# Loading the feed-forward weights of a chunk with two transfers in place of one

### What is the reference?

```python
HID = int(DIM * 4 * 2 / 3)          # 2730
h = shift_token(x)
h = (h - mu) / jnp.sqrt(var + 1e-05) * lg + lb
h = h @ w1 + b1                     # (n, 1024) @ (1024, 2 * HID)
a, g = jnp.split(h, 2, axis=-1)
h = a * jax.nn.gelu(g, approximate=False)
x = x + h @ w2 + b2                 # (n, HID) @ (HID, 1024)
```

### What was edited?

In `p3`, the full chunks' weights are loaded with one transfer for each half (`a` and `g`), 256 KB each, as the last chunk's already were; the keys and the semaphore are the same ones.

```diff
-                if wd == 128:
-                    src = self.scr_w1[l, 2 * cpi:2 * cpi + 2].rearrange(
-                        "g p m -> p g m")
-                    dst = W1X[:, sl * 2048:(sl + 1) * 2048].rearrange(
-                        "p (g m) -> p g m", g=2)
-                else:
-                    src = None
-                if src is not None:
-                    em("sync", lambda e, src=src, dst=dst: e.dma_start(out=dst, in_=src),
-                       reads=[f"SW1_{l}_{2 * cpi}", f"SW1_{l}_{2 * cpi + 1}"],
-                       writes=[f"W1X{sl}"], dma=True, dmasem=f"w1a{sl}", tag=tk + f"ad{cpi}")
-                else:
-                    for g in range(2):
+                for g in range(2):
+                    if wd == 128:
+                        gsrc = self.scr_w1[l, 2 * cpi + g]
+                        gdst = W1X[:, sl * 2048 + g * 1024: sl * 2048 + (g + 1) * 1024]
+                    else:
                         gsrc = self.scr_w1[l, 2 * cpi + g].rearrange(
                             "p (dc m) -> p dc m", m=128)[:, :, 0:wd]
                         gdst = W1X[:, sl * 2048 + g * 1024: sl * 2048 + (g + 1) * 1024].rearrange(
                             "p (dc m) -> p dc m", m=128)[:, :, 0:wd]
-                        em("sync", lambda e, gsrc=gsrc, gdst=gdst: e.dma_start(out=gdst, in_=gsrc),
-                           reads=[f"SW1_{l}_{2 * cpi + g}"],
-                           writes=[f"W1X{sl}"], dma=True, dmasem=f"w1a{sl}", tag=tk + f"ad{cpi}_{g}")
+                    em("sync", lambda e, gsrc=gsrc, gdst=gdst: e.dma_start(out=gdst, in_=gsrc),
+                       reads=[f"SW1_{l}_{2 * cpi + g}"],
+                       writes=[f"W1X{sl}"], dma=True, dmasem=f"w1a{sl}", tag=tk + f"ad{cpi}_{g}")
```

### What did one profiled run look like?

How to read it: one execution, slowest core, us unless ns; L and a number is a source line. 1 busy time by engine, 2 the same in 40 slices (tenths; PEclk the granted TensorE clock), 3 DMA queues, 4 the chain that set the end, 5 groups by cost and what they waited for, 6 DMA issues and landing times.

```text
span 6085.0 us, 58804 instructions; the slowest of 8 cores (6061.5 to 6085.0 us)
## 1 busy us (share of the span) xinstructions
PE 4376.2 (72%) x16456; PEld 1668.1 (27%) x16456; DVE 1837.5 (30%) x3633; ACT 1621.5 (27%) x3046; POOL 267.9 (4%) x446
## 2 busy tenths in 40 slices
PE   5676466666666888788886666666777777778777
PEld 2220122222221333333332222222123333233313
DVE  0326333334332222222214344333222222221261
ACT  3343233333333111111112333333421111111134
POOL 3220000000000000000000000000000000000000
PEclk9768566666667988898896666666788888888875
DMA  9992411111100333333331111110023333333302
GB/s 164 106 93 32 150 35 35 35 39 40 38 26 16 112 110 111 105 113 109 110 113 47 38 35 41 36 35 27 11 83 113 114 107 114 106 120 114 108 12 111
DMA packets 355014, 466.26 MB, mean 77 GB/s; under 512 B 167464, under 2 KB 186168, under 8 KB 352880
## 3 DMA queue, kind: packets, MB, share of 16 engines
q1 hardware_dynamic: 171904, 279.62, 14.5%
q0 software_dynamic: 133520, 93.39, 10.5%
q10 hardware_dynamic: 49280, 89.48, 4.9%
HBM read 471.40 MB, written 75.55 MB: 90 GB/s over the span
## 4 chain that ended last, share of the span: by engine, by line
PE 51%; DVE 15%; DMA 14%; ACT 9%; issue 9%; DVEq 1%; ACTq 0%; POOL 0%; SPq 0%; POOLq 0%
PE pb L360 10%; DMA sb_W1X<-scr_w 8%; PE pb L344 7%; PE pb L352 7%; PE pb L328 5%; PE pb L1008 5%; PE pb L312 4%; PE pb L544 2%; PE pb L336 2%; ACT sb_H L1203 2%; DMA sb_VWB<-scr_v 2%; DVE sb_TMP L1199 1%; DVE sb_TMP L1196 1%; ACT sb_AEX L1015 1%; PE pb L1061 1%
## 5 line engine op out<-in xcount | busy, mean ns | idle before, releaser
L344 PE MATMUL pb<-sb_H,sb_W1X 128*128 128x512 bf16 (+1 forms) x2816 | 1121.2, 398 | 487.3 <-ACT sb_H L1203 349.1
L352 PE MATMUL pb<-sb_H,sb_W1X 128*128 128x512 bf16 (+1 forms) x2816 | 1125.5, 400 | 0.0
L360 PE MATMUL pb<-sb_U,sb_W2B 128*128 128x512 bf16 (+1 forms) x2816 | 626.6, 385 | 33.9 <-DVE sb_U L1254 32.2
L1254 DVE SCALAR_TENSOR_TENSOR sb_U<-pb,sb_CP,sb_GEL 128x512 bf16<-128x512 f32 x352 | 264.1, 750 | 1166.3 <-ACT sb_GEL L1248 832.2
L1015 ACT ACTIVATE sb_AEX<-pb,sb_RNKT 128x128 bf16<-128x128 f32 (+1 forms) x960 | 492.8, 527 | 435.3 <-PE pb L1008 422.1
L344 PEld LDWEIGHTS pb<-sb_H,sb_W1X 128*128 128x128 bf16 (+1 forms) x2816 | 282.1, 100 | 988.9 <-issue 740.4
L1248 ACT ACTIVATE sb_GEL<-pb,sb_CP 128x512 f32<-128x512 f32 x352 | 241.9, 687 | 1164.3 <-PE pb L352 1160.8
L1008 PE MATMUL pb<-sb_Q2B,sb_K2B 64*128 64x128 bf16 (+1 forms) x960 | 400.6, 444 | 161.7 <-ACT sb_AEX L1015 160.8
L328 PE MATMUL pb<-sb_AEX,sb_VL 128*65 128x128 bf16 x2400 | 427.1, 310 | 99.9 <-DVE sb_AEX L1020 50.7
L312 PE MATMUL pb<-sb_HT,sb_QKVB 128*128 128x512 bf16 x1024 | 307.3, 457 | 139.3 <-DMA sb_QKVB<-scr_qkv 59.5
L360 PEld LDWEIGHTS pb<-sb_U,sb_W2B 128*128 128x128 bf16 (+1 forms) x2816 | 275.0, 99 | 385.5 <-issue 74.7
(11 more groups left out here) (147 smaller groups left out, 3637.1 us busy)
## 6 DMA issues: line engine op xcount, KB each, us to landing
sb_W1X<-scr_w SPq DMA_DIRECT2D x336, 512.0 KB, 3.5
sb_W2B<-scr_w ACTq DMA_DIRECT2D x336, 256.0 KB, 2.6
sb_QKVB<-scr_qkv SPq DMA_DIRECT2D x128, 256.0 KB, 2.6
scr_w<-w POOLq DMA_DIRECT2D x126, 256.0 KB, 35.5
sb_xstage<-x SPq DMA_DIRECT2D x32, 512.0 KB, 8.9
scr_x<-sb_XT SPq DMA_DIRECT2D x8, 2048.0 KB, 26.6
sb_VWB<-scr_v SPq DMA_DIRECT2D x128, 128.0 KB, 2.1
sb_WOSB<-scr_wo POOLq DMA_DIRECT2D x64, 256.0 KB, 3.3
```

Of the source, the lines that this page charges most:

```text
L344: last = e.matmul(out, lhsT, rhs, start=start, stop=stop)
L352: last = e.matmul(out, lhsT, rhs, start=start, stop=stop)
L360: last = e.matmul(out, lhsT, rhs, start=start, stop=stop)
L1254: e.scalar_tensor_tensor(out=dst, in0=PB[ab][0:wd, 0:512], scalar=self.cp(f"b1a{l}_{cpi}", wd), in1=gel[0:wd, :], op0=ALU.add, op1=ALU.mult),
```

### How long did it take before?

| what | value |
|---|---|
| time, two runs | 6092.97 and 6354.47 us, median 6223.72 |
| time of the profiled execution | 6086.68 us |
| its span on the slowest core | 6085.0 us |
| spans of the 8 cores | 6061.5 to 6085.0 us |
| TensorE matmul, busy | 4376.2 us (72%) |
| VectorE, busy | 1837.5 us (30%) |
| ScalarE, busy | 1621.5 us (27%) |
| mean granted TensorE clock | 0.768 of full speed |
| W1X loads | 336 of 512 KB, median 3.5 us from issue to landing |
| W1X loads in the chain that ended last | 8% of the span |
| L344 and L352, the chunk matmuls | 2816 each, 1121.2 and 1125.5 us busy |

### Faster or slower?

Slower: a run takes 3.8% more time than it did.

The kernel with two transfers takes 6322.28 us (median of 11 runs, 6309.94 to 6569.07) against 6188.35 us (median of 10, 6082.79 to 6354.47); the ratio is 1.038, 95% interval 1.0348 to 1.0411. It is slower. In the profiled executions the span grew from 6085.0 to 6315.8 us, by 230.8 us.

What follows compares the result with a forecast made beforehand. The prediction took the kernel, where the change acts, to be bound by a loop through the two W1X buffers. It added 374 us for pairs and 146 for the clock, 520 on 6090, giving 6610 us, range 6430 to 6820.

Steps and rivals of the forecast that it cites:

- The kernel gets slower, by the second transfer's wait for the first: W1X loads: both transfers write the same key, so the second waits for the first to land; chance of slower 0.95.
- A pair of chunks takes 2.46 us more: Loop through two W1X buffers: a pair goes from 7.39 to 9.85 us, 374 us over 152 pairs.
- The stretch chosen: Steady stretch from 2151.60 to 2158.99: two chunks in 7.39 us, 3.69 load and wake-up, 3.70 matmuls and release.
- Two transfers in series take 6.15 us from release to matmul: W1X loads of full chunks: priced like each tile's last chunk, 2.85 and 2.99 us one after the other.
- TensorE stands still for about 3 us in each pair: TensorE before W1X matmuls: the gap was claimed to grow to about 3 us.
- the granted clock falls after 60% of these stops: TensorE after the gaps: clock loss of 1.6 us in 60% of 152 gaps, 146 us more.
- two stops of the kernel before: TensorE gaps used as evidence: clock fell to 0.57 for 3.80 us in one tile, stayed at 1.00 in another.
- The row that it named for the second: Profile row cited for the tile where the granted clock stayed at 1.00 after the gap.
- The pair's cost arises 152 times: Chunks 2 to 20 of 16 tiles: 152 pairs, 374 us in all.
- The way to the other side: W1X loads: half-size transfers land sooner, half clock hides shorter waits; about 6180 us, within 2%, chance 0.04.

### Why was the prediction wrong in size and right in kind?

The forecast was 6610 us, 520 more than before; measured were 6309.94 us at the lowest, 227 more. The main cause of the measured outcome is the wait that the change put between the two transfers of a chunk. Both declare a write of the same half of `W1X`, so the helper makes SyncE wait for the first to land before it issues the second; and with only two buffers the time from the release of a buffer to the next matmul on it goes straight into the length of a pair of chunks, one on each buffer. The mean pair grew from 7.82 to 9.36 us, each tile's chunks by 14.45 us, and 16 tiles make 231 us of a span that grew by 230.8 us. With the same two transfers of 256 KB but a key and a semaphore of its own for each half, so that the second didn't wait, the kernel took 5972.42 us at its lowest against 6088.27 for the kernel before. There both transfers had landed 3.56 us after the first went out, against 5.32 with the wait and 3.71 for the one transfer of 512 KB: the splitting itself costs nothing here. With the wait kept and a third buffer it took 5931.74 us, and with a third buffer and one transfer 5893.09 us: once the loop is no longer closed over two buffers, the wait costs 39 us at most.

Point by point:

- The kernel gets slower, by the second transfer's wait for the first: right. The trace after shows 352 waits of SyncE for W1X loads, 831.0 us, and each pair of transfers end to end.
- A pair of chunks takes 2.46 us more (9.85 less 7.39): mis-sized; it measured 1.54 us (9.36 less 7.82). One part lay in the base. The stretch chosen showed a load of 3.45 us and a pair of 7.39 us; over the whole stage the 336 loads averaged 3.71 us and the pair 7.82 us. 0.43 us too little in 152 pairs is 65 us of forecast loss that the kernel before had already paid.
- Two transfers in series take 6.15 us from release to matmul, as the last chunk's do: the wrong stand-in. Those transfers fetch 42 of each 128 columns, in many short pieces, and took 2.85 and 2.99 us. The full halves are contiguous rows; in after, 336 such pairs took 5.32 us on average from the first's issue to the second's landing, and 5.43 us from release to matmul in the stretch shown above. The page before had the better stand-in in plain sight: other 256 KB loads, W2B and QKVB, at 2.6 us. The pair of chunks was 9.36 us, not 9.85: 0.49 us in 152 pairs, 75 us.
- TensorE stands still for about 3 us in each pair, and the granted clock falls after 60% of these stops, 146 us: this step failed. The idle time of a pair, about 2.2 us in the stretch (9.13 less two chunks of 3.45), is not one stop, as both buffers' loads come late: it is divided between the two chunks. TensorE's timeline of after, with the idle time in brackets:

```profile
2150.14 0.38 PE L344 MATMUL pb<-sb_H,sb_W1X 128*128 128x512 bf16 x1 [1.63 <-DMA sb_W1X<-scr_w]
2154.21 0.38 PE L344 MATMUL pb<-sb_H,sb_W1X 128*128 128x512 bf16 x1 [0.45 <-DMA sb_W1X<-scr_w]
2159.27 0.38 PE L344 MATMUL pb<-sb_H,sb_W1X 128*128 128x512 bf16 x1 [1.45 <-DMA sb_W1X<-scr_w]
2163.42 0.38 PE L344 MATMUL pb<-sb_H,sb_W1X 128*128 128x512 bf16 x1 [0.54 <-DMA sb_W1X<-scr_w]
```

  After stops of this length the full clock stayed. The window over nearly nine pairs of after, and one behind the last chunk's load (us, busy and count of each engine, granted clock, DMA share, GB/s):

```profile
2140.00:2220.00 80.00, 62.09 (x276) 26.86 (x277) 13.13 (x18) 11.88 (x18) 0.00 (x0) 1.00 0.38 113
2225.00:2230.00 5.00, 4.87 (x15) 2.05 (x16) 0.00 (x0) 0.00 (x0) 0.00 (x0) 0.66 0.17 57
```

  The granted clock is 1.00 (2.4 GHz) throughout the first, and falls only after the last, longer load of the tile (2.87 and 3.24 us). Counted over the chunks of all 16 tiles on core 7, where a fall is a granted clock under 0.97 in the 3 us behind the stop:

| TensorE idle in front of a W1X matmul | before: stops, falls | after: stops, falls |
|---|---|---|
| 1 to 2 us | 30, 0 | 125, 1 |
| 2 us and more | 16, 11 | 29, 19 |

  Nine falls more, where 60% of 152 pairs would be 91; at the 1.6 us that the forecast put on each they cost 14 us, a tenth of the term, and they are within the 9.36 us pair. The busy time agrees: 16.7 us more, with 72 more matmuls of over 500 ns (542 against 470). The forecast had looked at two stops of the kernel before, one with a fall and one without. The row that it named for the second ends at 2044.00, before the next matmul at 2045.13; the one behind it shows that the reading holds:

```profile
2044.00:2048.00 4.00, 2.87 (x14) 1.46 (x15) 0.23 (x1) 0.00 (x0) 0.00 (x0) 1.00 0.39 128
```

  So the share was fair for a stop of 3 us; it was the stop that didn't come.
- The pair's cost arises 152 times: right, 16 tiles of 9.5 pairs. Of the 520 us forecast, 65 were too much by the base, 75 by the serial load and 146 by the clock; 234 remain, against 231 measured.
- The way to the other side, that smaller transfers land sooner and the half clock hides them: its first half was true (2.6 us against 3.5), its second wasn't, since nearly the whole stage runs at the full clock (granted 0.97 before and 0.96 after, mean between the first and the last GELU of the tiles).

The Trainium skill, page "DMA: Bandwidth & Descriptors", section "Anatomy of one DMA — SWDGE (gpsimd) path", puts a fixed 2.0 us on a transfer and bytes over 436 GB/s beside it, measured on GpSimd's path. By that an estimate for 256 KB is 2.6 us and for 512 KB 3.2 us, so two in series 5.2, 2.0 more than one. The traces of this case, on SyncE's queue, show 2.6 and 3.5 us as medians from issue to landing: the first agrees, the second is longer, and the difference measured over the 336 full loads was 5.32 less 3.71, 1.6 us.

### What carries over to other kernels?

Here splitting a load was free while the pieces were in flight together, and cost 1.6 us a load when a shared key ordered them. Before splitting, see what each piece's wait is on, and give pieces of one buffer their own key; here the semaphore was made their own as well, and no run has one without the other. Where the length of a load shows up in full in the period of the loop, count the buffers: here a third one hid nearly all of even the serial load (0.9714 of the kernel before). Then look at the queue: waiting for its own transfers, SyncE's needed 3.45 us for a chunk, as long as TensorE, and had nothing to spare.

For a forecast, price a term by the mean over the stage and by transfers of the same shape, not by the one clean stretch and the nearest odd-shaped example. Where an effect hangs on the length of a stop, work out first how the idle time is divided among the stops, and then count the effect by length over the whole trace: the one of the kernel before already held 30 stops of 1 to 2 us with no fall of the clock, and 16 longer ones with 11.

### What did the runs show of the hardware that was not expected?

- Landing time grows much less than size here: 128 KB on 64 partitions took 2.5 us (median; other loads of 128 KB, VWB, 2.1), 256 KB on 128 partitions 2.6, 512 KB 3.5. In a chain of transfers their number counts for more than their bytes.
- Two transfers of 256 KB sent 0.47 us apart had both landed 3.56 us after the first went out, a little sooner than one of 512 KB with the same bytes (3.71 us; means of 336).
- A queue that waits for its own transfers becomes a resource: with four in series it took 8.45 us for a chunk and set the time alone, with no matmul left in that stretch of the chain; with two in series and three buffers it needed 3.45 us for a chunk, as long as TensorE.
- The granted clock fell after 1 of 125 stops of 1 to 2 us in the changed kernel, after 19 of 29 stops of 2 us and more, and with four transfers in series after all 97 stops of 4 us and more that began at full clock.
